# The steps along x of the deform tiles on GpSimd, in the pass without sampling

## What was changed

In the pass without sampling the subtraction is an instruction of GpSimd instead of VectorE. GpSimd waits for a new semaphore `edges_made` (the padded image has its borders) before the first tile, and for `side_x_used` (the second replacement along x of the tile before has read the buffer) before every tile. In the passes with sampling VectorE makes the steps as before.

```diff
+        pool_own, edges_made = sem("pool_own"), sem("edges_made")
...
+                if not sample:
+                    ch = Chain(pool, pool_own)
+
+                    def steps_of_rows(t):
+
+                        around = pad2_1[:, bass.ds(t * DROWS, DROWS + 2 * R), :]
+                        pool.wait_ge(side_x_used, t * 2 + 1)
+                        ch.named(ch.after().tensor_tensor(steps_x, around[:, :, 1:], around[:, :, :PAD2 - 1], ALU.subtract), steps_made, t + 1)
+
+                    pool.wait_ge(edges_made, 1)
+                    steps_of_rows(0)
+                    ch.restart()
+                    with pool.Fori(0, DTILES - 1) as t:
+                        steps_of_rows(t + 1)
+                        ch.restart()
+
...
-                    if h == 1 and following:
+                    if h == 1 and following and sample:
                         steps_of_rows(t + 1)
...
-                steps_of_rows(0)
+                if sample:
+                    steps_of_rows(0)
+                else:
+                    ch.after()
+                    v.nop().then_inc(edges_made, 1)
```

## What the kernel has to compute

```python
def _deform_offset(x, W_off):
    offsets_ = _conv2d_same(x, W_off)
    ...
    cy = jnp.clip(coords[..., 0], 0.0, h - 1)
    cx = jnp.clip(coords[..., 1], 0.0, w - 1)
    y0 = jnp.floor(cy)
    y1 = jnp.ceil(cy)
    x0 = jnp.floor(cx)
    x1 = jnp.ceil(cx)
    ...
    v_t = dy * (v_rt - v_lt) + v_lt
    v_b = dy * (v_rb - v_lb) + v_lb
    out = dx * (v_b - v_t) + v_t
    return out.reshape(b, c, h, w)
```

## Where the time went without the edit

| | before |
|---|---|
| median of 3 runs | 7952.37 us |
| profiled execution | 7947.85 us |
| its span | 7946.2 us |
| VectorE (DVE) busy | 5229.7 us, 66% |
| TensorE (PE) busy | 5065.5 us, 64% |
| GpSimd (POOL) busy | 5202.3 us, 65% |
| ScalarE (ACT) busy | 2713.1 us, 34% |
| the steps (L960) in the first pass | 12, of 1395 to 1398 ns |
| first and last of them | at 342.3 and 744.3 us |

### Its profile

One profiled execution on the slowest core, in us unless ns is written; L12 is line 12 of the kernel. 1 busy time (PEld: TensorE's weight loads), 2 busy tenths in 40 slices (PEclk: granted clock), 3 DMA queues, 4 the chain that ended last, 5 costly groups with the idle time before them and its releaser, 6 DMA issues. The chain is left out here.

```text
span 7946.2 us, 86862 instructions
## 1 busy us (share of the span) xinstructions
PE 5065.5 (64%) x27042; PEld 3301.5 (42%) x27042; DVE 5229.7 (66%) x5569; ACT 2713.1 (34%) x5192; POOL 5202.3 (65%) x5204
## 2 busy tenths in 40 slices
PE   5676876778877667678867767688776832222222
PEld 4343335545544336555544345455544421111111
DVE  6698567679963676689954676699854764444444
ACT  2487232256622312256612412276512300000000
POOL 0000037777777767777777777777777777777776
PEclk9888898988888889888988889888888965555555
DMA  3000144343343643343343643433344543333333
GB/s 86 24 0 9 44 137 125 111 127 102 100 132 112 187 150 109 110 126 101 101 136 111 184 151 111 131 101 100 119 120 139 164 128 113 113 112 113 113 113 104
DMA packets 444574, 887.65 MB, mean 112 GB/s; under 512 B 119136, under 2 KB 269976, under 8 KB 441294
## 3 DMA queue, kind: packets, MB, share of 16 engines
q0 software_dynamic: 248832, 679.81, 28.9%
q1 hardware_dynamic: 192078, 129.65, 5.7%
q10 hardware_dynamic: 3456, 75.50, 2.4%
HBM read 761.93 MB, written 121.53 MB: 111 GB/s over the span
## 5 line engine op out<-in xcount | busy, mean ns | idle before, releaser
L715 POOL DMA_INDIRECT gathered_corners<-gather_table,metas x5184 | 5195.4, 1002 | 2725.8 <-issue 1562.3
L1506 PE MATMUL ps<-ident,weighted_corners 128*128 128x128 f32 (+1 forms) x7680 | 1190.2, 325 | 880.9 <-DVE weighted_corners L809 851.4
L1506 PEld LDWEIGHTS ps<-ident,weighted_corners 128*128 128x128 f32 (+1 forms) x7680 | 1075.3, 163 | 1051.4 <-issue 685.5
L1247 ACT COPY sampled_by_channel<-ps 128x512 f32<-128x512 f32 x576 | 335.1, 582 | 3068.4 <-PE ps L1509 1563.7
L809 DVE TENSOR_TENSOR weighted_corners<-gathered_corners,ps 128x2304 f32<-128x2304 f32 x384 | 980.7, 2554 | 553.6 <-DMA gathered_corners<-gather_table,metas 431.6
L1586 PE MATMUL ps<-region,woff 128*128 (+2 forms) x3456 | 1190.7, 504 | 68.9 <-ACT ps L1366 45.7
L1509 PE MATMUL ps<-ident,weighted_corners 128*128 128x128 f32 (+1 forms) x960 | 228.8, 396 | 1316.3 <-DVE weighted_corners L828 1170.1
L1586 PEld LDWEIGHTS ps<-region,woff 128*128 128x128 f32 x3456 | 677.9, 199 | 547.4 <-issue 94.5
L1509 PEld LDWEIGHTS ps<-ident,weighted_corners 128*128 128x128 f32 (+1 forms) x960 | 152.1, 191 | 1387.2 <-issue 1255.2
L1493 PE MATMUL ps<-sampled_by_channel,w 128*64 128x256 f32 x2880 | 626.0, 425 | 12.1 <-ACT sampled_by_channel L1248 12.0
L822 DVE TENSOR_TENSOR ps<-gathered_corners,ps 128x1152 f32<-128x1152 f32 x136 | 185.3, 1363 | 595.6 <-DMA gathered_corners<-gather_table,metas 594.2
(11 more groups left out here) (233 smaller groups left out, 7444.1 us busy)
## 6 DMA issues: line engine op xcount, KB each, us to landing
gathered_corners<-gather_table,metas POOLq DMA_INDIRECT x5184
x_after_layer<-region ACTq DMA_DIRECT2D x8, 4608.0 KB, 15.1
gather_table<-work SPq DMA_DIRECT2D x192, 192.0 KB
region<-in_x_dram ACTq DMA_DIRECT2D x12, 1536.0 KB, 8.3
region<-x_after_layer ACTq DMA_DIRECT2D x4, 4608.0 KB, 16.0
res<-x_after_layer SPq DMA_DIRECT2D x144, 128.0 KB
out_dram<-ob SPq DMA_DIRECT2D x144, 128.0 KB
metas<-indices_and_weights SPq DMA_DIRECT2D x132, 90.0 KB
```

Source lines behind the costliest of these rows:

```text
L715: pool.indirect_dma_start(out=G[:, s % NG, k, :], out_offset=None, in_=table, in_offset=bass.IndirectOffsetOnAxis(ap=idx[:, s * KK + k:s * ...
L1247: nc.scalar.copy(VT[:, i, 0:4, 128 * t2:128 * t2 + 128], ps[:, 5, :].rearrange("p (k n) -> p k n", k=4))
L1506: mm = pe.matmul(out_m, W[:, q, 128 * m:min(128 * m + 128, KK * C)], ident[:, :], start=q == 0, stop=q == 3, is_transpose=True)
```

## Expected

VectorE was taken to set the pace where the change acts. Moving the steps saves at most 17.4 us (down to 7935), a hold-up of 1.45 us a tile leaves 1.4 us, so 7951 us, range 7933 to 7971.

## Timing with the edit

New time over old: 1.0015, so close to no change.

| | before | after |
|---|---|---|
| median of 20 runs each | 7951.32 us | 7962.66 us |
| range | 7938.51 to 7960.64 | 7956.14 to 7984.08 |
| ratio, with 95% interval | | 1.0015 (1.0008 to 1.0022) |
| span of the profiled execution | 7946.2 us | 7957.0 us |

The change makes the kernel 0.15% slower: 11.3 us by the medians, 6 to 17 us by the interval. That is less than the 0.2% of the forecast's bound, but it is clear of noise. The profiled executions differ by 10.8 us.

A forecast was written before the change was run, and what follows sets the result against it.

The forecast's parts named there:

- the forecast's bound: Whole kernel: chances 0.23 for faster by over 0.2%, 0.56 for within 0.2%, 0.21 for slower by over 0.2%.
- the hold-up: Deform tiles: VectorE and GpSimd hold each other up for half of 2.9 us, costing VectorE 1.45 us a tile; likeliest case.
- VectorE sets the pace in the first pass: Deform tiles: in 40 us VectorE is busy 35.93 us, ScalarE 33.64, TensorE 29.41; ScalarE can follow a faster VectorE.
- what the steps cost it: VectorE, second half of a deform tile: steps cost 1.58 us, 11 times on the path, at most 17.4 us or 0.22%.
- Its rival: Deform tiles: GpSimd holds VectorE up for all 2.9 us, 11 times 1.32 or about +15 us, 7967 us; no separate chance.
- nothing happens outside the first pass: Later passes: the prediction gave them no term, summing only the deform tiles where the change acts, 11 times.

## Looking back

### Why the prediction was right about the hold-up and wrong in its sum

The forecast was 7951 us, a gain of about 1 us, with 7933 to 7971 us as the range. The kernel took 7962.66 us: inside the range and within 0.2%, but measurably slower, by 11.3 us. The loss has two parts: the hold-up in the first pass, 2.4 us, which the forecast knew of and priced too low, and 8.9 us behind the first pass, which it left out. The second is the main cause.

**That VectorE sets the pace in the first pass, and what the steps cost it: right.** The forecast took 1.58 us a tile, 17.4 us in all, as the most that could come back. With VectorE making the steps of the first tile alone, the other eleven tiles using them again, and no subtraction on GpSimd, the tiles of the first pass took 17.5 us less, and the kernel took 7924.04 us against 7943.30 (ratio 0.9977).

**That GpSimd's subtraction and VectorE would hold each other up: right; its size was the first step that failed.** The forecast took as likeliest that VectorE would lose 1.45 us a tile, half of the 2.9 us that it estimated for the subtraction on GpSimd, which would have left 1.4 us of gain. The subtraction takes only 2.17 us when nothing is beside it. But VectorE doesn't lose half of that: its copy of 128x768 under a mask, whose operands both lie in SBUF, takes 2.83 us instead of 1.01 in each second half, 1.82 us of standing still. GpSimd starts beside the copy in front, waits 1.56 us for it (3.73 less 2.17), and then VectorE waits for nearly all of GpSimd's own 2.17 us. 11 times 1.82 us is 20.0 us, against 17.4 us saved, and the first pass measured 2.4 us more. With the steps back on VectorE and GpSimd's waits and loop kept, empty of the subtraction, the first pass and the time were those of before (7947.18 against 7946.42 us). With a memset by GpSimd in its place, which writes the same 128x1188 elements in 1.09 us beside the same copy, VectorE's copies kept their 1.87 and 1.01 us. With the subtraction made twice, the next instruction with two SBUF operands was held as well, 3.10 instead of 1.36 us. So a VectorE instruction with two SBUF operands and a GpSimd instruction that reads SBUF exclude each other, a whole instruction at a time. The Trainium skill, page "SBUF — State Buffer", section "Who interferes with whom", says that a VectorE instruction with two SBUF inputs contends with a GpSimd instruction that reads SBUF and not with one that only writes it; this case agrees on both halves. The forecast quoted the first half and gave it only half of its weight. Its rival, in which GpSimd holds VectorE up for its whole length, had the mechanism right and its size wrong: it put the first pass's loss at about 15 us, by a subtraction of 2.9 us, and so came to 7967 us; with the 1.82 us measured it is 2.6 us.

**That nothing happens outside the first pass: wrong, and this is the main cause of the measured slowdown.** The forecast took its sum over the first pass alone. 8.9 of the 11.3 us came from the later passes, whose instructions are the same. There GpSimd issues 5184 gathers one after the other and paces the kernel almost to its end; they took 5213.8 us in sum instead of 5195.4, and from the first to the last 6840.2 us instead of 6829.7. What the change alters there is where later code stands in the programs: VectorE's has lost instructions of the first pass in front of it, and GpSimd's has gained some. With VectorE's kept and GpSimd's waits and loop added, the gathers took 5194.6 us, as before. With 13 empty instructions added to the changed kernel in a branch that is never taken, and every GpSimd subtraction kept, the gathers took 5192.7 us and the kernel took 7944.22 us against 7944.16 for the one before (ratio 0.9997, 0.9987 to 1.0006). With a part of that same branch of the kernel before replaced by empty instructions, and nothing executed changed, the gathers took 5209.2 us, and the kernel 7950.83 us against the same 7944.16; the ratio of 1.0008 (0.9999 to 1.0017) is not clear of noise by itself. Four kernels had the changed one's VectorE program: itself, and those in which GpSimd made the steps of the first tile alone, wrote zeros in place of the other eleven tiles' steps, or made all the steps twice. Their gathers took 5208.8 to 5216.6 us whatever GpSimd did in the first pass; with the five kernels whose gathers were short, the one before among them, it was 5190.2 to 5195.6 us. So the loss behind the first pass comes from the place of code, not from the subtractions.

How small shifts in time can cost is visible in the deform tiles of the second pass. Timeline of the kernel after, VectorE and GpSimd:

```profile
1839.39 1.90 DVE L1009 COPY_PREDICATED work<-lower_mask,work 128x1536 f32<-128x1536 int32 x1
1839.49 2.58 POOL L716 DMA_INDIRECT gathered_corners<-gather_table,metas  x1 [0.30 <-issue]
```

And the same place in the kernel before:

```profile
1841.66 1.95 DVE L992 COPY_PREDICATED work<-lower_mask,work 128x1536 f32<-128x1536 int32 x1
1841.69 0.95 POOL L715 DMA_INDIRECT gathered_corners<-gather_table,metas  x1 [0.30 <-issue]
1842.94 1.46 POOL L715 DMA_INDIRECT gathered_corners<-gather_table,metas  x1 [0.30 <-issue]
```

A gather that starts 0.10 us behind the long copy is held until that copy has ended and takes 2.58 us; one that starts 0.03 us behind it gets through in 0.95 us, and the one behind it loses 0.5 us. Less than a tenth of a microsecond in the order of two engines decides between 1.6 us and 0.5 us, and since a tile's period here is nearly a whole number of gathers (34 in 48.4 us in the kernel after, mostly 35 in 48.5 to 48.6 us in the one before), the same thing tends to happen tile after tile: from the 520th to the 864th gather, 488.3 us instead of 481.6, which alone is 6.7 us.

What stays open is the link between: through which delay the place of VectorE's code moves its instructions against the gathers wasn't isolated. Nor do the runs give a rule for good and bad places, and none shows that more or fewer instructions are better. Counted without the labels of branches, the places with long gathers were 5 nearer to the beginning and 1 further than before, and those with short ones 2 nearer, the same, and 8 further. The kernel with 13 instructions added, and the one before, also passed through the bad order in single tiles, so the place shifts how often it is met, not whether.

### What to carry to other kernels

Work moved from VectorE to GpSimd is off the path only if it doesn't read SBUF while VectorE runs instructions with two SBUF operands. Otherwise VectorE can pay nearly GpSimd's full time: here 1.82 us a tile for a subtraction that took GpSimd 2.17 us and VectorE itself 1.40. A write-only instruction went beside it at no cost. And an edit can shift another stream elsewhere in the kernel through the layout of the program alone: before a tenth of a per cent or two is ascribed to a change, add instructions that are never executed, at more than one number of them, and measure again.

### What the runs showed of the hardware that was not expected

- Instructions of VectorE that are never executed changed the sum of GpSimd's 5184 gathers: 13 added to a branch of the changed kernel took it from 5213.8 to 5192.7 us, and other instructions in the same branch of the kernel before took it from 5195.4 to 5209.2 us.
- Gathers issued by GpSimd are held up by VectorE's copies under a mask with mask and data in SBUF (2.2 to 2.6 us instead of 0.95), and by other VectorE instructions with two SBUF operands too. In this stretch of the kernel before, a gather that starts 0.55 us behind such a sum takes 1.62 us and ends 0.81 us behind it, as the gather above ended 0.79 us behind its copy of 1.95 us:

```profile
1799.32 1.36 DVE L1004 TENSOR_TENSOR work<-work 128x1152 f32<-128x1152 f32 x1
1799.87 1.62 POOL L715 DMA_INDIRECT gathered_corners<-gather_table,metas  x1 [0.30 <-issue]
```

  Beside the copies whose mask lies in PSUM most kept their 0.95 us, as in this stretch of the kernel after (L1000 has its mask in PSUM):

```profile
1834.56 4.69 DVE L1000 COPY_PREDICATED work<-ps,work 128x1920 f32<-128x1920 int32 x2 [0.81 <-DVE weighted_corners L826]
1835.74 0.95 POOL L716 DMA_INDIRECT gathered_corners<-gather_table,metas  x1 [0.30 <-issue]
1836.99 0.95 POOL L716 DMA_INDIRECT gathered_corners<-gather_table,metas  x1 [0.30 <-issue]
```

- When both engines had work that excludes the other's, neither was starved: GpSimd's subtraction got in between two copies that stood 0.03 us apart, and, with two subtractions 0.07 us apart, VectorE's copy got in between them.
